# Values joined per pair of heads, half of the bias added by DMA, and ScalarE copying all transposed probabilities before the exponential

**Profiler page.** One profiled execution on the slowest core, in us unless ns is written; L12 is line 12 of the kernel. 1 busy time (PEld: TensorE's weight loads), 2 busy tenths in 40 slices (PEclk: granted clock), 3 DMA queues, 4 the chain that ended last, 5 costly groups with the idle time before them and its releaser, 6 DMA issues.

```text
span 4563.9 us, 92970 instructions
## 1 busy us (share of the span) xinstructions
PE 4236.8 (93%) x30529; PEld 4007.8 (88%) x30529; DVE 4061.5 (89%) x6810; ACT 3514.8 (77%) x4023; POOL 165.6 (4%) x80
## 2 busy tenths in 40 slices
PE   5769999999999999999999999999999999999978
PEld 4659989898999989898989999898989999898974
DVE  6779989898998989898998989898989989898987
ACT  5658878787877878787878878787878778787861
POOL 0000000000000000000000000000000000000000
PEclk8679999999999999999999999999999999999989
DMA  1011000011001010100101010000101010101000
GB/s 54 1 50 41 20 30 27 30 34 33 31 20 47 17 44 13 39 27 30 34 18 45 20 44 20 30 27 30 34 25 39 20 44 20 31 26 39 25 30 24
DMA packets 73581, 138.14 MB, mean 30 GB/s; under 512 B 7549, under 2 KB 41038, under 8 KB 73166
## 3 DMA queue, kind: packets, MB, share of 16 engines
q1 hardware_dynamic: 73166, 132.96, 9.0%
HBM read 132.42 MB, written 0.52 MB: 29 GB/s over the span
## 4 chain that ended last, share of the span: by engine, by line
issue 74%; PE 11%; POOL 3%; DVE 3%; DMA 2%; SPq 0%; DVEq 0%; POOLq 0%; ACT 0%
PE banks L570 3%; PE banks L596 3%; PE banks L428 2%; DMA ctxT_in<-in_ctxT 2%; POOL ctxT L406 1%; POOL sd L397 1%; POOL ctxT L404 1%; DVE prob L975 1%; PE banks L554 1%; DVE nb_next L820 1%; PE banks L549 0%; PE banks L526 0%; PE banks L542 0%; PE banks L529 0%; DVE hT L949 0%
## 5 line engine op out<-in xcount | busy, mean ns | idle before, releaser
L820 DVE SCALAR_TENSOR_TENSOR nb_next<-relu,negc,nb_next 128x1601 f32<-128x1601 f32 x1038 | 1999.1, 1929 | 5.1
L689 ACT ACTIVATE relu<-dist,coef 128x3202 f32 (+1 forms) x552 | 1692.9, 3067 | 101.8 <-DVE nb_next L820 43.0
L596 PE MATMUL banks<-ctxN,probT 128*128 (+2 forms) x13468 | 1588.6, 275 | 0.0
L596 PEld LDWEIGHTS banks<-ctxN,probT 128*128 128x128 f32 (+1 forms) x13468 | 1545.2, 192 | 0.0
L570 PE MATMUL banks<-ctxT,qk_sb 128*128 (+1 forms) x6240 | 1356.6, 368 | 78.0 <-issue 49.8
L570 PEld LDWEIGHTS banks<-ctxT,qk_sb 128*128 128x128 f32 x6240 | 1164.6, 195 | 144.7 <-issue 116.0
L732 ACT ACTIVATE prob<-prob,nm 128x1601 f32<-128x1601 f32 x520 | 850.5, 1635 | 514.3 <-DVE nm L975 511.4
L744 ACT ACTIVATE probT<-banks 128x512 f32<-128x512 f32 (+1 forms) x2076 | 940.9, 505 | 263.0 <-PE banks L428 259.5
L428 PE MATMUL banks<-ident,prob 128*128 128x128 f32 (+1 forms) x6939 | 948.3, 275 | 52.0 <-ACT nb_cur L711 39.3
L428 PEld LDWEIGHTS banks<-ident,prob 128*128 128x128 f32 (+1 forms) x6939 | 817.0, 142 | 88.6 <-ACT prob L700 41.5
L975 DVE CUSTOM_DVE_ANT_0 prob<-banks,nb_cur 128x1200 f32<-128x1200 f32 x520 | 729.5, 1403 | 80.6 <-PE banks L570 71.2
(11 more groups left out here) (128 smaller groups left out, 2208.3 us busy)
## 6 DMA issues: line engine op xcount, KB each, us to landing
wpair<-in_wpair SPq DMA_DIRECT2D x132, 320.0 KB, 2.9
dist<-in_fside SPq DMA_DIRECT2D x18, 1601.0 KB, 7.9
maskb<-in_mask SPq DMA_DIRECT2D x19, 800.5 KB, 4.1
ctxT_in<-in_ctxT SPq DMA_DIRECT2D x17, 800.5 KB, 4.5
ctxN<-in_ctx SPq DMA_DIRECT2D x17, 768.0 KB
wf<-in_wf SPq DMA_DIRECT2D x34, 256.0 KB, 2.8
dist<-in_wexp SPq DMA_DIRECT2D x8, 256.0 KB, 2.6
bf<-in_bf SPq DMA_DIRECT2D x17, 64.0 KB, 4.0
```

What stands on the lines that cost most here:

```text
L596: last = mat(psum[:, bank, 0:P], probT[0:m, k % 2, t, :], ctxN[0:m, of_step, t, :], start=(t == 0), stop=(t == TT - 1))
L689: fun(relu[:, buf], slot, ACT.Relu, bias=coef[:, 1, bass.ds(n, 1)], scale=coef[:, 0, bass.ds(n, 1)]).then_inc(relu_done, 1)
L820: last = v.scalar_tensor_tensor(out=out[:, ft, :], in0=relu[:, buf, ft, :], scalar=negc[:, bass.ds(n, 1)], in1=start, op0=ALU.mult, op1=AL ...
```

**Starting point.**

- time, median of three: 4571.66 us
- the profiled execution: time, span: 4565.76 us, 4563.9 us
- TensorE matmul busy: 4236.8 us (93%), 30529 instructions
- TensorE weight load busy: 4007.8 us (88%)
- VectorE busy: 4061.5 us (89%)
- ScalarE busy: 3514.8 us (77%)
- GpSimd busy: 165.6 us (4%)
- granted TensorE clock, mean: 0.962
- DMA moved: 138.14 MB, 30 GB/s

**Computes.**

```python
def _attention(x, src, dist, bias, Wq, Wk, Wv, Wo, Wth, bth, Wto, bto):
    q = jnp.einsum('bfd,dnh->bfnh', x, Wq) * H ** (-0.5)
    k = jnp.einsum('btd,dnh->btnh', src, Wk)
    v = jnp.einsum('btd,dnh->btnh', src, Wv)
    hbias = jax.nn.relu(dist[..., None] @ Wth + bth)        # 32 hidden values per element of dist
    qs_bias = (hbias @ Wto + bto)[..., 0]
    logits = jnp.einsum('btnh,bfnh->bnft', k, q)
    logits = logits + bias + qs_bias[:, None]
    w = jax.nn.softmax(logits, axis=-1)
    out = jnp.einsum('bnft,btnh->bfnh', w, v)
    return jnp.einsum('bfnh,nhd->bfd', out, Wo)
...
for i in range(L):
    y = _attention(_norm(x), encoder_outputs, ...)
    x = x + y
    y = jax.nn.relu(_norm(x) @ Wf1[i] + bf1[i]) @ Wf2[i] + bf2[i]
    x = x + y
```

**Modification.** Values are now projected per pair of heads (V0 to V3, from the transposed context that is loaded anyway), so the untransposed context and VO are gone. The product of probabilities and values is made for both heads of a pair together (PVa, PVb, one for each row tile), its result already transposed, with the two heads in the two halves of the partitions; the outputs are projected (O) and scaled by the sums' inverses at the end. Banks 6 and 7 have queues of their own. Of the bias, row tile 0 is made as before; for row tile 1 VectorE writes a term and GpSimd issues two DMAs that add it to the sum. The relu is written with a knot and a slope, with a line added once per step. ScalarE copies values and queries and makes one half of the context's split, VectorE the other. On ScalarE the four groups of transposed probabilities are copied before the unit's exponential; before, two stood ahead of it and two behind.

The order of small products in the four slots:

```diff
-MIDDLE = [("PV", "VO", "Q"), ("PV", "QK"), ("PV", "OT"), ("PV", "Y")]
+BANK6 = {
+    "MIDDLE": (("Q",), ("V3", "PVb"), ("O",), ("PVa",)),
...
+BANK7 = {
+    "MIDDLE": (("V2",), ("QK",), ("V0",), ("V1",)),
```

TensorE, product of probabilities and values:

```diff
-            def unit_pv(s, u, k, number, bank, of_step):
-                n = s * UNITS + u
-
-                pe.wait_ge(turn_copied, TG * (n + 1) + 2)
-                pe.wait_ge(mm_copied, number + 1)
-                for t in range(TT):
+            def both_pv(s, u, n, p, tiles):
+
+                if 0 in tiles:
+                    pe.wait_ge(six_copied, n)
+                    pe.wait_ge(turn_copied, 4 * (s * UNITS + (u - 2)) + 6)
+                for t in tiles:
                     m = rows_of(t)
-                    last = mat(psum[:, bank, 0:P], probT[0:m, k % 2, t, :], ctxN[0:m, of_step, t, :],
-                               start=(t == 0), stop=(t == TT - 1))
-                last.then_inc(mm, 1)
+                    for h in range(2):
+                        last = mat(psum[h * HD:(h + 1) * HD, 6, 0:P], value[0:m, p % 2, t, h * HD:(h + 1) * HD],
+                                   probT[0:m, h, t, :], start=(t == 0), stop=(t == TT - 1))
+                if TT - 1 in tiles:
+                    last.then_inc(six, 1)
```

TensorE's order in a slot, and the small products that are new:

```diff
+                elif name == "O":
+
+                    pe.wait_ge(wo_ld[p % 2], 32 * (s * (PAIRS // 2) + (p // 2 + 1)))
                     for ft in range(FT):
+                        last = mat(ps[:, ft * S:(ft + 1) * S], outT[:, ft, :],
+                                   wo[:, p % 2].rearrange("p h d -> p (h d)"), start=True, stop=True)
...
+                    for i, t in enumerate(tiles_of(int(name[1]))):
+                        last = mat(ps[:, i * P:(i + 1) * P], ctxT_in[:, t * P:(t + 1) * P], wpair[:, p % 2, 2, :],
+                                   start=True, stop=True)
...
+                    unit_scores(s, u, k, p % 2)
+                    turns = kind != "OPENING" or k >= 1
+                    by_halves = mains and mains[0][0:2] == "PV"
+                    if by_halves:
+                        n = number(mains[0], kind, q, p)
+                        both_pv(s, u, n, pair_of(mains[0], p), range(0, 8))
+                    if turns:
+                        unit_turn(s, u, (0, 1))
+                    if by_halves:
+                        both_pv(s, u, n, pair_of(mains[0], p), range(8, TT))
+                    else:
+                        for name in mains:
+                            bank6(name, s, number(name, kind, q, p), pair_of(name, p))
+                    if "QK" in names7:
+                        bank7("QK", s, number("QK", kind, q, p), pair_of("QK", p), number("Q", kind, q, p))
+                    if turns:
+                        unit_turn(s, u, (2, 3))
+                    for name in names7:
+                        if name != "QK":
+                            bank7(name, s, number(name, kind, q, p), pair_of(name, p))
```

GpSimd, the added terms:

```diff
+            def add_term(s, u):
+
+                pool.wait_ge(made, s * HID + u + 1)
+                apart(pool)
+                for i, (lo, hi) in enumerate(HALVES):
+                    if not (isinstance(u, int) and u == 0):
+                        pool.wait_ge(added[i], 16 * (s * CHAINED + u))
+                        apart(pool)
+                    nc.gpsimd.dma_start(nb_next[:, BY_DMA, lo:hi], relu[:, u % 2, BY_DMA, lo:hi], accum_op=ALU.add
+                                        ).then_inc(added[i], 16)
```

ScalarE's slot:

```diff
-                    bias_relu((s + 1) * HID + u, k % 2, dist[:, (s + 1) % 2])
-                    if turned_before:
-                        unit_copy(s, u - 1, (k - 1) % 4, (0, 1))
-                    unit_exp(s, u, k)
-                    if turned_before:
-                        unit_copy(s, u - 1, (k - 1) % 4, (2, 3))
...
+                    if k == 0 and kind != "OPENING":
+                        value_copy("V1", IN7["second"] - 1 if q is None else
+                                   q * IN7["turn"] + (IN7["opened"] + IN7["at"][p] - 1), p)
+                    elif k == 1:
+                        value_copy("V2", number("V2", kind, q, p), p)
+                    elif k == 3:
+                        value_copy("V0", number("V0", kind, q, p), p + 1)
+                    turns = kind != "OPENING" or k >= 1
+                    bias_relu((s + 1) * HID + u, k % 2, dist[:, (s + 1) % 2], slice(0, 1))
+                    if turns:
+                        unit_copy(s, u, (0, 1))
+                    if p == PAIRS - 1 and k == 2:
+                        split_high(s + 1, (s + 1) % 2)
+                    if turns:
+                        unit_copy(s, u, (2, 3))
+                    unit_exp(s, u, k, p % 2)
+                    if k == 0:
+                        query_copy(number("Q", kind, q, p))
```

VectorE's slot, with the outputs' sum (O) and the term for the DMA:

```diff
+            def make_term(n, buf, slot):
+                v.tensor_scalar(relu[:, buf, BY_DMA, :], slot[:, BY_DMA], knot[:, bass.ds(n, 1)],
+                                slope[:, bass.ds(n, 1)], ALU.max, ALU.mult).then_inc(made, 1)
...
+                        for ft in range(FT):
+                            before = xs[:, s % B, ft] if p == 0 and h == 0 else xcur[:, ft]
+                            last = v.scalar_tensor_tensor(out=xcur[:, ft], in0=ps[:, (2 * ft + h) * P:(2 * ft + h + 1) * P],
+                                                          scalar=rinv[:, 2 * ft + h:2 * ft + h + 1], in1=before,
+                                                          op0=ALU.mult, op1=ALU.add)
...
-                    bias_term(*term, [0], out)
+                    bias_term(*term, p == 0 and k == 0, [0], nb_cur if closes else nb_next)
...
-                    for name in kind[k]:
-                        if name == "PV":
-                            unit_norm(s, u - 2, (k - 2) % 4, base + off, 6 + (odd + off) % 2,
-                                      parity if k >= 2 else 1 - parity)
-                        elif name:
-                            copy(name, s, base + off, 6 + (odd + off) % 2, *pair_of(name, p, parity))
-                        off += 1 if name else 0
-                    bias_term(*term, [1], out)
+                    for name in names6:
+                        if name not in FIRST and name != "Q":
+                            copy6(name, s, number(name, kind, q, p), pair_of(name, p))
+                    if u >= 2:
+                        for i in range(2):
+                            dve.wait_ge(added[i], 16 * (s * CHAINED + (u - 1)))
+                            apart(dve)
+                    make_term(*term, slot)
+                    for name in names7:
+                        if name[0] != "V":
+                            copy7(name, s, number(name, kind, q, p), pair_of(name, p))
```

More of the change, by code:

```diff
@@ L30 @@
 CUT = 3 * WIDE
+HALVES = ((0, 800), (800, T))
 FILT, FB = 512, 4
@@ L69, with turn_of, pair_of @@
 CHAIN_SA = 3 + 4
-CHAIN_STEP = 2 * 4 + 1
-def task_number(s, local):
-    return OPENED + s * TASKS + local
+CHAIN_STEP = 2 * 4 + 1 + 1 + 1 + PAIRS
 def opening(emit):
[L81 to L109, removed]
+    emit(0, 0, "OPENING", None)
+    emit(0, 1, "MIDDLE", None)
+def turn_of(s, emit):
+    for p in ORDER:
+        emit(s if p >= AHEAD else s + 1, p, kind_of(p), s)
+def pair_of(name, p):
+    if name in ("Q", "QK", "V0", "V1"):
+        return p + 1
+    if name in ("PVb", "O"):
+        return p - 1
+    return p
 def weights_row(s, p):
@@ L328, in _ @@
             load_ctxT(0)
-            load_ctxN(0, 0)
             load_ffn(0)
[L332 to L335, removed]
+            opening(pair)
             with sp.Fori(0, STEPS) as s:
[L337 to L360, removed]
@@ L362, in _ @@
+                turn_of(s, pair)
                 sp.wait_ge(x_written, B + s + 1)
@@ L398, in root, with pair @@
                                         ).then_inc(std_ready, 1)
[L400 to L406, removed]
+            def add_term(s, u):
[7 more added lines that the diff above has]
+                                        ).then_inc(added[i], 16)
+            def pair(s, p, kind, q):
+                for k in range(4):
+                    u = 4 * p + k
+                    if p == 6 and k == 1:
+                        root(B + NORMS * s + 1, FT)
+                    elif p == 0 and k == 3 and q is not None:
+                        root(B + NORMS * s, FT)
+                    if u < CHAINED:
+                        add_term(s, u)
             with pool.Fori(0, B) as n:
@@ L411, in _ @@
             root(B, FT)
-            split_ctxT(0, 0)
+            opening(pair)
             with pool.Fori(0, STEPS) as s:
[L415 to L418, removed]
+                turn_of(s, pair)
             for n in range(3):
@@ L546, in task @@
                         pe.wait_ge(ffn_ld, 16 * 4 * s)
                     for i in range(2):
-                        f = 2 * int(kind[1]) + i
+                        f = 2 * int(name[1]) + i
```

(82 more changed lines are left out.)

437 lines of the change are left out of this document (262 added, 175 removed).

**Forecast.** TensorE, busy 93% of the span, was taken to bound the units. Its lower work, with uneven slots, gave 7.2 us a unit from 7.94; 520 times 0.74 saved is 385 us: 4190 us, range 4000 to 4600.

**Effect.** The edit cost 3.5% of the run time.

The changed kernel takes 4731.83 us (median of three, 4728.66 to 4732.19) against 4571.66 us: a ratio of 1.0347, 95% interval 1.0324 to 1.0371. It is 3.5% slower, and outside the range that was forecast. The profiled execution took 4732.19 us with a span of 4730.3 us; the mean granted TensorE clock fell from 0.962 to 0.942.

The account below looks back on a forecast made before the run.

Parts of the forecast that it names:

- TensorE's busy time: Cheaper value product and dropped output products, less the added value projection, take TensorE from 7.5 to 6.6-7.0 us a unit.
- VectorE's at 6.3: VectorE must follow TensorE: with one bias term, normalised outputs and ticks gone, roughly 6.3 us a unit.
- ScalarE's at 5.9: ScalarE halves its 3.07 us relu, takes value and query copies, and drops to 5.9 us a unit.
- 1.88 us for a bias term: Of VectorE's two bias terms at 1.88 us, one stays; the other becomes a pass of maybe 1.06 us and an accumulating DMA.
- The uncertain point: Value product, two heads alternating on 64 of 128 output partitions: about 1.5 to 1.9 us if halves run at once.
- halves in turn: Strongest rival, value product on TensorE: about 1.1 us a unit back, 8.5 us a unit, 4860 us; slower overall 0.24.
- The DMA rival: Next rival: 820 KB added per unit, in sequence, takes 4 us, or 8 if accumulating costs twice; then 4600 us.
- slots are uneven: Value products sit in two slots of four, about 8.5 against 6.5 us, partly not evened out: 7.2 us a unit.
- 520 times 0.74 saved: Whole kernel: 520 units each save 0.74 us from 7.94, 385 us in all, giving 4190 us.
- the copies delay the exponential: On ScalarE, copies ahead of the exponential make it wait for the last transposes; no size given.

**Why the prediction was wrong.**

**What made the kernel slower.** One wait. The last value product of a pair (V3) is the first thing of slot 1 on TensorE, ahead of that unit's scores, and its PSUM bank is held by the queries' product until ScalarE has copied it. With all four groups of transposed probabilities and the exponential ahead of the query copy, that copy came 4 us after the product, and TensorE, which runs in order, stood still 2.26 us in each pair; the scores, and VectorE behind them, began that much later. Moving the query copy alone to the middle of ScalarE's copies took the kernel from 4731.83 to 4423.36 us: 308 us, where the whole change had cost 160. In the two traces this is 293 us of waiting and 71 us of scores at the lower clock that go, less 58 us of a new wait. Without the wait the change is a gain of 3.2% (ratio 0.9678, 0.9662 to 0.9694).

**The work of the engines was judged nearly rightly.** I put TensorE's busy time at 6.6 to 7.0 us a unit (from 7.5), VectorE's at 6.3 and ScalarE's at 5.9. A window of the changed kernel gives 7.2, 6.2 and 5.5 (227.60, 197.00 and 173.69 us of 260, times 8.20). TensorE's is above its range: it fell by 0.4 and not by 0.5 to 0.9, with some scores at the lower clock. (The forecast's 1.88 us for a bias term is that of single instructions; the mean in its rows is 1.93.) The uncertain point, that the two heads' halves of the joined product run at once, held: the product took 1.40 us a unit where I had 1.5 to 1.9, 54 ns an instruction, and 97 when all tiles of one head went ahead of the other's, which cost 457 us. So the forecast's strongest way to a slower kernel, halves in turn, was not the one that came; its price of 1.1 us a unit was right, since the product then grew by 1.04.

**The DMA rival was smaller than its price.** I allowed a chain of 8 us a unit. The two accumulating DMAs landed in 5.8 and 4.0 us, within a unit of 8.2, and cutting them to an eighth took off 57 us in the changed kernel and 34 us in the fastest one. In ordinary slots they cost nothing: four slots take 30.3 us with the wide DMAs and with the narrow. The cost lies at the step's end, and 30 of the 57 us are a stop of TensorE that the profile puts down to issue and that went from 5.1 to 3.2 us a step.

**The steps that failed** are two, both in the sentence that turns busy times into a unit's time and a saving: "slots are uneven (about 8.5 against 6.5 us) and some of that is not evened out: 7.2 us a unit", and 520 times 0.74 saved from 7.94.

The first put the waits between the engines at nothing. I priced a slot by its busiest engine and did not follow who frees bank 6 for whom: the wait of 2.26 us a pair is why an ordinary unit, one between the first and the last pairs of a step, took 7.57 us (30.29 / 4) and not 7.2. With the query copy moved it took 6.99, in slots of 8.0 and 6.0 us, so the prices of the slots themselves were not too low. I did name that the copies delay the exponential, but gave it no price, and not what stands behind the exponential on ScalarE. All that the sum needed was in the diff: V3 in the list of products that go first, the query copy last in ScalarE's slot 0, both in bank 6.

The second set the price of an ordinary unit against a mean. The 7.94 us of the kernel before hold the end of each step, with the FFN's products, the waits around them and the stop put down to issue; its ordinary units took 7.31 (29.24 / 4), and a step 20.0 us more than its ordinary slots, 0.62 us a unit. The change left that as it was (20.3 us). So even 7.2 was only 0.11 us a unit under the kernel before, some 60 us and not 385. With the forecast's 7.2 read so, as its slots of 8.5 and 6.5 say, the 542 us between forecast and measurement add up: the step's ends are 325 (16 times 20.3), ordinary units of 7.57 in place of 7.2 are 190 (512 of them), and an opening that is 24 us longer (the first of these steps begins at 390 and not at 367 us) makes it 539.

**The order that the change's title names** costs too, but not mainly here. Putting the exponential back between the copies took off 26 us (4705.40) while the query copy came late, since V3 then waited 2.59 us; with the query copy early it took off 80 us (4423.36 to 4343.10).

**What kept the repaired kernel above 4190 us** is the step's end and the longer opening, and not its ordinary units, which at 6.99 us are under the forecast's 7.2. With the query copy early, moving V3's copy from VectorE to ScalarE gave 24 us, issuing the joined product whole 32 us, the exponential between the copies 80 us; all four together 4298.13 us, ratio 0.9404 (0.9391 to 0.9417), with ordinary units of 6.7 us and still 20.5 us a step beyond them. With the DMAs narrowed as well, which leaves bias terms out, it is 4264.58. Moving V3's copy, and in the changed kernel narrowing the DMAs, each took some 3 us a step off the step's end; what else could be had there was not tried.

**What to carry to other kernels.**

When several small products share one PSUM bank, write down for each who empties it, where that copy stands in its engine's order, and where the next user of the bank stands in TensorE's: a product of 0.25 us that stands ahead of the large ones turns a late copy of 0.76 us into a stop of TensorE, and of VectorE behind it. When work is taken off a full engine the queues decide the time, so price the order of the copies and not only the busy times. Set the price of an ordinary slot against an ordinary slot: a mean over a long stretch also holds what happens once a step, and a change that leaves that alone does not save it (here 0.62 of 7.94 us a unit). When the result is slower after such a change, read the largest new wait first: here moving two lines turned 3.5% slower into 3.2% faster.

**What the runs showed of the hardware.**

- Two float32 products into different halves of the output partitions ran at once when their instructions alternated by head (54 ns each; the matmuls of the two heads start 6 to 7 ns apart, one pair every 109 to 110 ns). When one head's tiles all came first they started 109 ns apart, and only around the change from one head to the other did some run at once (97 ns on average). What a page states on this agrees: the Trainium skill, TensorEngine Tiling (Array Packing), Key Properties, has tiles execute in parallel.
- Each change between products of 64 and of 128 output partitions left a gap of 0.17 to 0.27 us in the weight loads; in the same timelines value products and the scores behind them, both of 128, follow each other without one. Issuing the product whole, with half of the changes, gave 32 us. The Trainium skill, TensorEngine Tiling (Array Packing), Key Properties, says that changing the tiling mode drains TensorE; the gaps here agree.
- After a stop of 2.2 us TensorE's scores ran once at a granted clock of 0.56 (3.60 us in place of 2.12) and another time, after a stop of 2.24 us, at 1.00 (2.12 us).
- A pair of accumulating DMAs of 400 KB from SBUF to SBUF landed in 4.0 and 5.8 us, at 0.87 us (median) of GpSimd for each, while the other engines were at work; making each 50 KB brought the landing to 2.7 us and took 0.8 to 1.2% off the kernel.
